# A four-layer graph network on one core: value rounds moved within a head, block tables loaded piece by piece, and the adjacency turned in its first pass

### What is the reference?

```python
x = _layernorm(x + _L0_gnn_ref(x, adj, W0, b0))   # relu((D^-1/2 (A+I) D^-1/2 x) W0 + b0)
x = _layernorm(x + _L1_gnn_ref(x, adj, ...))      # graph attention, one head
x = _layernorm(x + _L2_gnn_ref(x, adj, adj, Wq, Wk, Wv, Wo))
x = _layernorm(x + _L3_gnn_ref(x, adj, W3, b3))   # relu(D^-1/2 (A+I) D^-1/2 (x W3^T + b3))

def _L2_gnn_ref(x, spatial_encoding, edge_encoding, Wq, Wk, Wv, Wo):
    q = (x @ Wq.T).reshape(d, n, h)      # d = 128 heads of width h = 8
    k = (x @ Wk.T).reshape(d, n, h)
    v = (x @ Wv.T).reshape(d, n, h)
    a = jnp.einsum('dnh,dmh->dnm', q, k) * scale
    a = a + spatial_encoding + edge_encoding         # both are adj
    a = jax.nn.softmax(a, axis=2)
    out = jnp.einsum('dnm,dmh->dnh', a, v).reshape(n, h * d)
    return out @ Wo.T
```

### What does the change do?

1. Value rounds: wide blocks run round 3 at unit 9 and round 4 at unit 10, where both stood at unit 10; narrow blocks run rounds 0 and 1 at unit 5, 2 and 3 at unit 9, and 4 at unit 10. Round 5 still runs in unit 0 of the next head. In narrow blocks ScalarE copies the finished sums at unit 2 of the next head, where it did at unit 0.
2. Block change: the single semaphore of the tables becomes six, one per piece. A piece's load starts when the last head's value rounds have passed it, and each engine waits for a piece where it first uses it. Rows of the next block load as the last head's maxima leave each tile.
3. Layer 0: each tile of 128 rows is read once, summed by VectorE and turned by TensorE; ScalarE keeps all turned copies; blocks are stored, the last two stay in place and the other four are read back for the product, which now has the form of layer 3's, with a norm for each block.

```diff
         def rounds_at(s, u):
-            return {3: (0,), 5: (1,), 7: (2,), 10: (3, 4)}.get(u, ())
+            if s.kind is MAIN:
+                return {3: (0,), 5: (1,), 7: (2,), 9: (3,), 10: (4,)}.get(u, ())
+            return {5: (0, 1), 9: (2, 3), 10: (4,)}.get(u, ())
...
-                            if rnd == ROUNDS - 2:
+                            if u == UNITS - 1:
                                 pe.wait_ge(exp_done[s.j], UNITS - 1)
-                            values(s, rnd)
+                            values(s, rnd, turn == 1 and after)
...
-                        if u == 0 and before:
+                        if u == (0 if s.kind is MAIN else 2) and before:
                             act.wait_ge(pv_rounds, ROUNDS * turn + ROUNDS)
                             keep_sums(before)
...
+        def wait_tables(eng, s, u):
+            e = u // 2
+            eng.wait_ge(tables_in[e], TABLES[e] * (block_number(s.kind, s.b) + 1))
+            settle(eng)
...
                 if after:
+                    for e in range(5):
+                        sp.wait_ge(tables_left, 5 * block_number(kind, b) + e + 1)
+                        settle(sp)
+                        load_tables(ahead[0], e)
                     sp.wait_ge(tables_free, block_number(kind, b) + 1)
                     settle(sp)
-                    load_tables(ahead[0])
+                    load_tables(ahead[0], 5)
...
+                if leaving and cc == NC - 1 and t < s.kind.nt - 1:
+                    dve.drain().then_inc(rows_left, 1)
...
+                if after:
+                    for t in range(min(kind.nt - 1, ahead[0].kind.nt)):
+                        sp.wait_ge(rows_left, rows_left_until(kind, b) + t + 1)
+                        settle(sp)
+                        load_rows(ahead[0], [t])
...
+            for n in range(T):
+                r = rows_of(n)
+                pe.wait_ge(natural_in[n % NAT], 16 * (n // NAT + 1))
+                for g in range(GROUPS):
+                    count = GROUPS * n + g
+                    if count >= 4:
+                        pe.wait_ge(tile_kept, count - 3)
+                    for c in range(4 * g, min(4 * g + 4, T)):
+                        mm = pe.transpose(psS[0:rows_of(c), count % 4, c % 4 * P:c % 4 * P + r],
+                                          natural[n % NAT][0:r, c * P:c * P + rows_of(c)], ident[0:r, 0:r])
+                    mm.then_inc(tile_turned, 1)
...
+                    for c in range(T):
+                        r = rows_of(c)
+                        if i == 0 and c % BT == 0:
+                            pe.wait_ge(*((y0_ready, 1) if L == 0 else (y3_ready, c // BT + 1)))
+                        pe.matmul(psS[:, i % 2, 0:cols_of(b)], y[0:r, c, :], turned_block[i % 2][0:r, c, 0:cols_of(b)],
+                                  start=(c == 0), stop=False, skip_group_check=True)
+                        if i and c == 4:
+                            make_tiles(i - 1)
```

More of the change, by code:

```diff
@@ L171, in program @@
                  .rearrange("p (a h e c) -> p a h e c", a=3, h=HD, e=2) for i in range(4)]
-        late = arena[:, BIG_W + W_AT:BIG_W + MEM_W + RING_W]
+        late = arena[:, BIG_W + WORK_AT:BIG_W + MEM_W + RING_W]
         TURNED_W = T * BW
-        turned_block = [late[:, 0:TURNED_W].rearrange("p (c n) -> p c n", c=T),
-                        bigf[:, 0:TURNED_W].rearrange("p (c n) -> p c n", c=T)]
+        turned_block = [bigf[:, 0:TURNED_W].rearrange("p (c n) -> p c n", c=T),
+                        late[:, 0:TURNED_W].rearrange("p (c n) -> p c n", c=T)]
+        NAT = 4
+        natural = [*(bigf[:, TURNED_W + i * N:TURNED_W + (i + 1) * N] for i in range(NAT - 1)),
+                   late[:, TURNED_W:TURNED_W + N]]
         F9 = (HD + 1) * P
@@ L195, in program @@
         w_turned, w_kept = sem("w_turned"), sem("w_kept")
-        rs_in = [sem(f"rs_in{j}") for j in range(2)]
+        natural_in = [sem(f"natural_in{i}") for i in range(NAT)]
+        tile_turned, tile_kept = sem("tile_turned"), sem("tile_kept")
+        turned_out = [sem(f"turned_out{j}") for j in range(2)]
         rs_done = sem("rs_done")
         deg = sem("deg")
[L200 to L205, removed]
+        y0_ready = sem("y0_ready")
+        turned_in = {L: [sem(f"l{L}_turned_in{j}") for j in range(2)] for L in (0, 3)}
+        sums_made = {L: sem(f"l{L}_sums_made") for L in (0, 3)}
+        sums_kept = {L: sem(f"l{L}_sums_kept") for L in (0, 3)}
+        tiles_made = {L: sem(f"l{L}_tiles_made") for L in (0, 3)}
+        tiles_taken = {L: sem(f"l{L}_tiles_taken") for L in (0, 3)}
         ln_z, ln_step, ln_var, ln_std, ln_x = sem("ln_z"), sem("ln_step"), sem("ln_var"), sem("ln_std"), sem("ln_x")
@@ L221, in program @@
         pj_out = [sem(f"pj_out{j}") for j in range(2)]
-        turned_out = [sem(f"turned_out{r}") for r in range(4)]
         at_clear = sem("at_clear")
         rows_in = [sem(f"rows_in{t}") for t in range(BT)]
-        tables_in, tables_free = sem("tables_in"), sem("tables_free")
+        tables_in = [sem(f"tables_in{e}") for e in range(6)]
+        rows_left, tables_left, tables_free = sem("rows_left"), sem("tables_left"), sem("tables_free")
         kq_max_in = [sem(f"kq_max_in{j}") for j in range(2)]
@@ L278, in program, with first_of_block, rows_leave, rows_left_until @@
         CLEARED = 15
-        TABLES = 17
+        TABLES = (48, 48, 48, 48, 48, 32)
         def block_number(kind, b):
             return b if kind is MAIN else MAIN.blocks + b
+        def first_of_block(s):
+            return isinstance(s.k, int) and s.k == 0 and s.j == 0
+        def rows_leave(s):
+            return isinstance(s.k, int) and s.k == LAST - 1 and s.j == 1 and next_block(s.kind, s.b)
+        def rows_left_until(kind, b):
+            return (MAIN.nt - 1) * b if kind is MAIN else (MAIN.nt - 1) * MAIN.blocks + (REST.nt - 1) * b
+        def wait_tables(eng, s, u):
+            e = u // 2
+            eng.wait_ge(tables_in[e], TABLES[e] * (block_number(s.kind, s.b) + 1))
+            settle(eng)
         def heads_of(kind, b, k):
@@ L351, in rounds_at, with cols_of, resident, loads_until @@
         def rounds_at(s, u):
-            return {3: (0,), 5: (1,), 7: (2,), 10: (3, 4)}.get(u, ())
+            if s.kind is MAIN:
+                return {3: (0,), 5: (1,), 7: (2,), 9: (3,), 10: (4,)}.get(u, ())
+            return {5: (0, 1), 9: (2, 3), 10: (4,)}.get(u, ())
         def spread(n, u):
             return min(n, -(-u * n // UNITS))
[L359 to L365, removed]
+        GROUPS = -(-T // 4)
+        ORDER = {0: (4, 5, 0, 1, 2, 3), 3: (0, 1, 2, 3, 4, 5)}
+        assert NB == 6
+        def cols_of(b):
+            return min(BW, N - b * BW)
+        def resident(L, i):
+            return L == 0 and i < 2
+        def loads_until(L, i):
+            return 80 * (i // 2 + (L == 3))
         def z_or_y(L):
@@ L393, in load_adj, with load_natural, pieces, store_turned @@
                     sp.dma_start(big[0:TAIL, j, 1, 0:c1 - c0], adj[r0 + P:N, c0:c1]).then_inc(s[j], 16)
+            def load_natural(n):
+                r = rows_of(n)
+                sp.dma_start(natural[n % NAT][0:r, :], adj[n * P:n * P + r, :]).then_inc(natural_in[n % NAT], 16)
+            def pieces(b):
+                for c0, c1 in ((0, 6), (6, 12), (12, 18), (18, T - 1)):
+                    yield (adj_t[c0 * P:c1 * P, b * BW:b * BW + cols_of(b)].rearrange("(c p) n -> p c n", p=P), P, c0, c1)
+                yield adj_t[(T - 1) * P:N, b * BW:b * BW + cols_of(b)].unsqueeze(1), TAIL, T - 1, T
+            def store_turned(b):
+                for rows, r, c0, c1 in pieces(b):
+                    sp.dma_start(rows, turned_block[b % 2][0:r, c0:c1, 0:cols_of(b)]).then_inc(turned_out[b % 2], 16)
+            def load_turned(L, i, part):
+                b = ORDER[L][i]
+                for rows, r, c0, c1 in list(pieces(b))[part:part + 1 if part < 3 else None]:
+                    sp.dma_start(turned_block[i % 2][0:r, c0:c1, 0:cols_of(b)], rows).then_inc(turned_in[L][i % 2], 16)
             sp.dma_start(ident[:, :], ident_in).then_inc(in_small, 16)
-            sp.wait_ge(cleared, 2)
-            load_adj(0, rs_in)
-            load_adj(1, rs_in)
+            sp.wait_ge(cleared, 3)
+            for n in range(NAT):
+                load_natural(n)
             for w, src in enumerate((wq, wk, wv)):
@@ L410, in _ @@
             sp.dma_start(xn[0:TAIL, T - 1, :], x[(T - 1) * P:N, :]).then_inc(in_x, 16)
[L411 to L429, removed]
+            for n in range(T):
+                if n + NAT < T:
+                    sp.wait_ge(tile_turned, GROUPS * (n + 1))
+                    sp.wait_ge(rs_done, n + 1)
+                    load_natural(n + NAT)
+                if n % BT == BT - 1 or n == T - 1:
+                    sp.wait_ge(tile_kept, GROUPS * (n + 1))
+                    store_turned(n // BT)
+            for j in range(2):
+                sp.wait_ge(turned_out[j], 80 * (NB // 2))
```

(149 more changed lines are left out.)

255 lines of the change are left out of this document (67 added, 188 removed).

### What did one profiled run look like?

The page is one execution under the profiler, slowest core; times in us unless marked ns, Lnnn a source line. Parts: engine busy times, 40 slices in busy tenths (PEclk is TensorE's granted clock), DMA queues, the critical chain, the costliest instruction groups (busy, mean ns, idle before and its releaser), DMA issues. The chain is left out here.

```text
span 14482.8 us, 289919 instructions
## 1 busy us (share of the span) xinstructions
PE 13404.9 (93%) x87490; PEld 5763.1 (40%) x87490; DVE 12402.5 (86%) x39688; ACT 12329.7 (85%) x14237; POOL 4835.2 (33%) x9237
## 2 busy tenths in 40 slices
PE   5889999999999998999999899999989999899998
PEld 3333333333333333333333333333334444444445
DVE  3778888888888887888888788888879999799995
ACT  1679999988999998999999899999989999799994
POOL 0023333333333333333333333333333333333331
PEclk8889999999999999999999999999999999999999
DMA  6442222232222222222222222222223233323334
GB/s 270 162 113 60 60 60 60 59 72 68 55 54 55 54 55 80 55 55 55 55 55 55 80 55 55 55 55 54 54 73 74 74 74 74 83 74 74 74 74 142
DMA packets 1185411, 1071.50 MB, mean 74 GB/s; under 512 B 723066, under 2 KB 1019018, under 8 KB 1175786
## 3 DMA queue, kind: packets, MB, share of 16 engines
q1 hardware_dynamic: 1185318, 1070.34, 28.7%
HBM read 974.25 MB, written 107.16 MB: 75 GB/s over the span
## 5 line engine op out<-in xcount | busy, mean ns | idle before, releaser
L1423 DVE CUSTOM_DVE_ANT_0 arena<-psP,arena 128x452 f32<-128x452 f32 (+3 forms) x16896 | 9861.3, 621 | 1522.7 <-PE psP L810 1373.8
L1119 ACT ACTIVATE arena<-psS 128x1024 f32<-128x1024 f32 (+1 forms) x8448 | 7650.7, 916 | 1211.2 <-PE psS L815 1037.8
L815 PE MATMUL psS<-arena 75*128 75x512 bf16 (+1 forms) x16896 | 5289.3, 357 | 490.8 <-ACT psS L1097 464.7
L810 PE MATMUL psP<-arena 72*128 72x452 bf16 (+1 forms) x16893 | 5397.1, 361 | 297.3 <-DVE part_max L1423 284.7
L1097 ACT ACTIVATE psS<-arena 128x1024 f32<-128x1024 f32 (+1 forms) x4608 | 4271.9, 927 | 291.8 <-DMA arena<-adj_t 145.7
L847 PE MATMUL psO<-arena 128*32 128x512 f32 (+4 forms) x36864 | 4018.4, 523 | 0.0
L810 PEld LDWEIGHTS psP<-arena 72*128 72x128 bf16 (+1 forms) x16893 | 1748.5, 106 | 4019.8 <-DVE part_max L1423 2404.1
L1242 POOL TENSOR_TENSOR arena<-arena 9x512 f32<-9x512 f32 (+1 forms) x2304 | 2626.5, 1140 | 184.1
L1440 DVE TENSOR_TENSOR psS<-psS,arena 128x512 f32<-128x512 f32 (+1 forms) x3840 | 2425.8, 632 | 89.2 <-PE psS L815 89.0
L815 PEld LDWEIGHTS psS<-arena 75*128 75x128 bf16 x16896 | 1566.8, 99 | 1824.4 <-ACT psS L1097 1162.1
L837 PE MATMUL psS<-ident,arena 128*128 128x128 f32 (+1 forms) x14080 | 2122.6, 269 | 0.0
(11 more groups left out here) (131 smaller groups left out, 2589.5 us busy)
## 6 DMA issues: line engine op xcount, KB each, us to landing
arena<-k_parts SPq DMA_DIRECT2D x1536, 380.8 KB
arena<-q_parts SPq DMA_DIRECT2D x3072, 24.0 KB
arena<-v_tiles SPq DMA_DIRECT2D x768, 88.0 KB, 3.0
arena<-in_adj SPq DMA_DIRECT2D x20, 2708.0 KB, 12.8
arena<-in_adj SPq DMA_DIRECT2D x38, 1354.0 KB, 8.6
adj_t<-arena SPq DMA_DIRECT2D x105, 256.0 KB, 2.0
arena<-q_parts SPq DMA_DIRECT2D x1536, 15.5 KB
arena<-adj_t SPq DMA_DIRECT2D x15, 1536.0 KB
```

The costliest lines, as they stand in the source:

```text
L810: pe.matmul(psP[0:r, c % 3, 0:w], q_max[s.j][0:KQ, t * P:t * P + r], k_max[s.j][0:KQ, cc * CW:cc * CW + w], start=True, stop=True).then_in ...
L815: return pe.matmul(psS[:, pair(s.j, u) + x, 0:kind.w].rearrange("p (t n) -> p t n", t=kind.nt), k_exp[s.j][0:KQ + 3, c * P:(c + 1) * P], q ...
L1119: act.activation(probs[:, u, :, 0:w], psS[:, slot:slot + 2, 0:w], ACT.Exp, scale=2.0)\
L1423: dve.tensor_tensor_reduce(junk[0:r, c % 3, 0:w], psP[0:r, c % 3, 0:w], adj_rows[0:r, t, cc * CW:cc * CW + w], 1.0, LOWEST, ALU.add, ALU.m ...
```

### How fast was the old version?

| what | value |
|---|---|
| time, median of 3 runs | 14487.93 us (14487.86 to 14506.92) |
| profiled execution, its own time | 14484.62 us |
| span of its profile | 14482.8 us |
| TensorE busy | 13404.9 us (93%) |
| VectorE busy | 12402.5 us (86%) |
| ScalarE busy | 12329.7 us (85%) |
| GpSimd busy | 4835.2 us (33%) |
| mean granted clock of TensorE | 0.979 |

### Faster or slower?

Change in run time: -1.8%.

The changed kernel takes 14,237.7 us (14,229.8 to 14,243.1), against 14,487.9 us before: a ratio of 0.9824 with an interval of 0.9807 to 0.9841, 250 us less. It is faster by 1.8%, as forecast, but by less than the 403 us of the sum. One execution of one experiment (single rounds in the narrow blocks) ran its second narrow block at half clock and took 14,743.0 us; comparisons use the other executions.

The account below looks back on a forecast made before the run. TensorE was taken to set the pace of 768 heads run one after another; 113 (wide heads) + 90 (narrow heads) + 140 (block changes) + 60 (start) = 403 us less, so 14,085 us, range 13,920 to 14,270.

Parts of the forecast that it names:

- The wide heads: Wide blocks: round 3 at unit 9 fills TensorE's 0.53 us pause before unit 10; 0.22 us x 512 heads = 113 us.
- The narrow heads: Narrow blocks: joined rounds save about 0.15 us, a pair at unit 9 fills 0.42 us; 0.35 us x 256 = 90 us.
- The forecast's way of ending slower: Single rounds cost wide heads 113 us, narrow heads stall 0.5 us on ScalarE, block changes' gain lost: 14,600 us; slower 0.05.
- The block changes: Five block changes: loading each piece as the last head leaves it hides 140 us of 170 us of waits.
- Layer 0: Kernel start: turning moves under the row sums and one full adjacency read goes, 29 MB of stores and reads remain; 60 us.

### Why was the prediction right in sign and wrong in the narrow blocks?

A value round is one of the six groups of matmuls in which TensorE sums the values of a head; a unit is one of the 11 groups of 256 keys whose logits TensorE makes and whose exponentials ScalarE takes. The time fell by 250 us where 403 us were forecast. **The main cause of the gain is value round 3 of the wide heads, moved from behind unit 10 to ahead of it.** With that alone undone, the kernel took 14,465.7 us instead of 14,237.7 us, and the wide head 18.83 us instead of 18.37 us. **The second is the block change**, 167 us by the trace. **What took about 200 us back is the pairing of rounds in the narrow heads**: with the old placement there and the rest of the change kept, the kernel took 14,043.5 us.

1. *The wide heads.* The forecast was that round 3 fills TensorE's pause of 0.53 us, that two single rounds cost 0.22 us more than a pair, and that of the 0.31 us left 0.22 us a head are won, 113 us. The mechanism was right and the size was off by two: 0.46 us a head in the mean, 234 us by the trace. The price of splitting was taken from durations (2 x 1.07 - 1.92 = 0.22 us). In these rows an instruction's duration reaches past the start of the next one, so the distance between starts is the price: a pair held TensorE from 5001.70 to 5003.56, 1.86 us, and two singles now hold it 2 x 1.00 us, so splitting costs 0.14 us. The pause, too, was longer from start to start: it and the two score matmuls ahead of it took 1.08 us, and two such matmuls now take 0.48 us, so it was worth 0.60 us. 0.60 - 0.14 = 0.46 us, as measured.

2. *The narrow heads.* This step failed. It took TensorE alone to set the pace there, and said that joining rounds saves it about 0.15 us, that a pair at unit 9 fills the pause of 0.42 us, and so 90 us are won. The head got longer instead, from 13.41 to 13.95 us, to 14.20 us in the mean. The saving on TensorE is there (2 x 0.70 us for two singles, 1.25 us for a pair), and the pause before unit 10 did go. But in that head TensorE is not alone in setting the pace: VectorE has 12.4 us of work in 13.41 us and ScalarE 12.1 us (1510.73 and 1479.27 us busy over 122.3 heads). With rounds only at units 5, 9 and 10, TensorE goes through the first units ahead of what VectorE can take and waits for it (its weight loads for scores 2.00 us a head, where it was 0.59 us); then it makes a pair for 1.25 us, in which VectorE gets no scores and ScalarE no logits. The three score banks and two logit slots do not carry them over: VectorE's wait for TensorE went from 0.80 to 1.49 us a head and ScalarE's from 1.05 to 1.42 us. The idle time of engines so nearly full was not made up later in the head.

   That this is the mechanism, and not TensorE's own time or the later copy of the sums, was run. The copy moved back alone left the narrow head at 13.95 us and the time at 14,231.3 us. With VectorE's scan halved the pairs cost 0.36 us (13.73 against 13.37 us), so VectorE alone was not it. With ScalarE's exponentials halved too, they cost nothing (12.62 against 12.68 us). Nor is the place at unit 9 at fault: with the rounds taken one by one at units 3, 5, 7, 9 and 10, a narrow head took 13.26 us in the mean in the one block traced at full clock, 0.15 us less than with the old placement. Which of the two pairs costs more, and ScalarE's relief without VectorE's, were not run. In this order of removal the 0.79 us of the mean split into 0.25 us for the clock, 0.18 us that go with VectorE and 0.42 us that go with ScalarE, less the 0.06 us that the pairs themselves save. The forecast's way of ending slower had the narrow heads stall by 0.5 us on ScalarE; a loss of that size came (0.54 us without the clock), but on VectorE as well.

3. *The clock.* The forecast had nothing on it. In the narrow blocks with pairs the granted clock fell to 1.2 GHz (0.51) for 3.4 us every 85 to 99 us, six or seven heads; a dip lengthens the head that it meets by about 1.6 us, 0.25 us a head in the mean, 64 of the 201 us. In 41 of the 42 dips of the narrow blocks it begins at the same place of a head to within 0.3 us, near the end of the stretch without value rounds, where TensorE goes at VectorE's pace; in the trace a pair then took 2.43 us from start to end where it takes 1.32 us. With the old placement no dip is there, nor with the pairs and the halved scan. That the waits on VectorE bring it is the likely reading, not shown; what exactly trips it stays open. The Trainium skill, "TensorE: Matmul & The Clock Gate", section "A second HAM failure mode: psum-queue depth-cycling", tells, of another kernel, of frequent short idle times between groups of matmuls that make the clock swing between its two levels; this trace agrees as far as it goes, with dips to 0.51 and no long pause ahead of them (8.40 us of 8.70 us recorded as busy).

4. *The block changes.* Forecast 140 us, measured 167 us. The waits for tables and rows went from 170 to 24 us; the slow clock that used to follow each stall (0.66 and 0.63 in two 20 us stretches around a change before) mostly went with them, which the sum had left out. This part was read from the traces and not undone by itself. The narrow heads' loss and the wide heads' gain, each measured by undoing it, leave 250 + 194 - 228 = 216 us for the rest, if the parts add up; the trace gives 167 + 51 - 3 = 215 us for the block changes, layer 0 and the end.

5. *Layer 0.* Forecast 60 us, measured 51 us from the start to the first finished head. Turning under the row sums delays the product: it starts at 169.7 us, where the turning and multiplying of the first block started at 110.6 us. The stores now stand among the first reads, and TensorE stops for up to 15.5 us for reads between groups of four tiles; that the stores hold the reads up is likely, not shown. But the product takes 22 us a block, where it took 43 us with the turning in it.

The time lay in the forecast's range by luck: two gains that were put too low (the wide heads by 121 us, the block changes by 27 us) made up for about half of the narrow heads' 291 us (90 us forecast as a gain, 201 us measured as a loss). The forecast's slower ending was not added up right either: its 113 us and 0.5 x 256 = 128 us on top of the time before give 14,729 us, not 14,600 us.

A busy share would not have told the narrow loss: TensorE was 96.3% busy in the narrow blocks before and after, with heads 5.9% longer. The Trainium skill, "Perfetto Trace Analysis", section "Identifying the Most-Contended Engine", says that matmul busy time is not a good measure of how near TensorE is to its roofline; this trace agrees as far as it goes, with 96.3% at both lengths of the head, while the share of the weight loads fell from 48.5% to 46.3%.

### What carries over to other kernels?

Where three engines are each within some 10% of the period, as here, spread the block of work that feeds nobody evenly between the pieces that feed the others; the 0.15 us that joining two rounds saved was lost several times over when the others ran dry behind them. Price a reordering from start to start, not by durations, and check for each engine how long its input buffers last while the other is away. Fill a pause with work that can stand there without emptying another stretch: a single round at unit 9 won 0.46 us a head in the wide blocks and 0.15 us in a narrow one, while a pair there, with the rounds of units 3 and 7 joined to others, lost 0.79 us.

### What did the runs show of the hardware that was not expected?

TensorE's granted clock fell to 0.51 for 3.4 us at a time in a loop whose records show it 96% busy, with no pause between recorded matmuls longer than 0.24 us in its steady part. It stayed at 1.00 with the same instructions in the old order (13.41 us a head against 13.95 us), where the longest such pause was 0.43 us and the busy share the same, and with half of VectorE's scan. So here neither the busy share nor the longest pause told which order would lose the clock.
